# One kernel, an attention block beside a masked feed-forward layer: pipelined key steps, a bias moved into the exp, and a split of the squares

## What was changed

In the cluster stage every second square goes to GpSimd as a product, and the two PSUM tiles are doubled, taken in turn by groups. In the attention stage a step's value matmuls are issued after the next step's score matmul and exp. In the 19 heads with `SLOPES[h] * 448` not over 40, the distance is taken from a fixed query position of the half and not from each query, which the softmax cancels; it is then one value per key and goes into the exp as its bias, straight from PSUM. In those heads VectorE still adds a masked table (`bt2v`, 128 wide) to the first 128 columns of a step on the diagonal, and such a step has two exps. Two small tables are loaded more (16 tiles of 128x128, and 128x32).

```diff
--- before.py
+++ after.py
-                    ps_d = e3.enter_context(nc.psum_tensor("d3pd", [65, 512], F32))
-                    ps_q2 = e3.enter_context(nc.psum_tensor("d3pq", [1, 512], F32))
+                    ps_d2 = [e3.enter_context(
+                        nc.psum_tensor(f"d3pd{i}", [65, 512], F32))
+                        for i in range(2)]
+                    ps_q22 = [e3.enter_context(
+                        nc.psum_tensor(f"d3pq{i}", [1, 512], F32))
+                        for i in range(2)]
...
-                    q_done = [0, 0, 0, 0]
-                    psd_free_ac = 0
-                    psd_free_dv = 0
+                    q_done = [(AC.ch, 0), (PO.ch, 0), (AC.ch, 0), (PO.ch, 0)]
+                    psd_free_ac = [0, 0]
+                    psd_free_dv = [0, 0]
                     for tg in range(16):
+                        ps_d = ps_d2[tg % 2]
+                        ps_q2 = ps_q22[tg % 2]
                         ins = None
                         for kc in range(NKC):
                             s = (tg * NKC + kc) % 4
+                            sqe = AC if s % 2 == 0 else PO
...
-                                   waits=[(DV.ch, b_done[s]),
-                                          (AC.ch, q_done[s])])
+                                   waits=[(DV.ch, b_done[s]), q_done[s]])
...
-                            q_done[s] = AC.op(
-                                "activation", xsq[s][:], xtt[s][:], AF.Square,
-                                waits=[(dsq[s], dsq[s].n),
-                                       (PE.ch, x_done[s])])
+                            if sqe is AC:
+                                q_done[s] = (AC.ch, AC.op(
+                                    "activation", xsq[s][:], xtt[s][:],
+                                    AF.Square,
+                                    waits=[(dsq[s], dsq[s].n),
+                                           (PE.ch, x_done[s])]))
+                            else:
+                                q_done[s] = (PO.ch, PO.op(
+                                    "tensor_tensor", xsq[s][:], xtt[s][:],
+                                    xtt[s][:], ALU.mult,
+                                    waits=[(dsq[s], dsq[s].n),
+                                           (PE.ch, x_done[s])]))
...
                                 waits=[(PE.ch, mpe)])
                         v_done[s] = PE.ch.n
                         vaug_ready = DV.ch.n
+                        steep = SLOPES[h] * 448.0 > 40.0
+                        if not steep:
+                            DV.op("tensor_scalar", biasall[:], basecol[:],
+                                  SLOPES[h], None, ALU.mult,
+                                  waits=[(sq[6], bt_m), (AC.ch, bias_free)])
+                            bias_ready = DV.ch.n
...
                             ilo = 4 * half
                             ihi = ilo + 4
+                            pend_av = None
+
+                            def do_av(kt, exp_m, imin_h):
+                                nonlocal pcnt
+                                ins = None
+                                for i in range(imin_h, ihi):
+                                    ins = PE.raw(
+                                        "matmul", ps_o4[i - ilo][:, 0:129],
+                                        ebuf[kt % 2][:, (i - ilo) * 128:
+                                                     (i - ilo + 1) * 128],
+                                        av[:, kt, :],
+                                        start=(kt == 0), stop=(kt == 2 * i + 1),
+                                        skip_group_check=True,
+                                        waits=(exp_m +
+                                               [(DV.ch, vaug_ready),
+                                                (AC.ch, ps_o_free)]
+                                               if i == imin_h else ()))
+                                return PE.mark(ins)
+
...
-                                           (DV.ch, s_done[p])])
+                                           (DV.ch, s_done_dv[p]),
+                                           (AC.ch, s_done_ac[p])])
                                 mS = PE.mark(ins)
-                                s_done[p] = DV.op(
-                                    "scalar_tensor_tensor", tbuf[p][:, 0:cw],
-                                    btv[:, kt, c0:c0 + cw], SLOPES[h],
-                                    ps_s[p][:, 0:cw], ALU.mult, ALU.add,
-                                    waits=[(PE.ch, mS), (sq[6], bt_m),
-                                           (AC.ch, t_done[p])])
                                 el0 = c0 - ilo * 128
-                                t_done[p] = AC.op(
...
-                                exp_m = t_done[p]
-                                ins = None
-                                for i in range(imin_h, ihi):
...
-                                e_done[eb] = a_done[s] = PE.mark(ins)
+                                has_edge = kt >= 2 * ilo
+                                exp_waits = []
+                                if steep:
+                                    s_done_dv[p] = DV.op(
+                                        "scalar_tensor_tensor", tbuf[p][:, 0:cw],
+                                        btv[:, kt, c0:c0 + cw], SLOPES[h],
+                                        ps_s[p][:, 0:cw], ALU.mult, ALU.add,
+                                        waits=[(PE.ch, mS), (sq[6], bt_m),
+                                               (AC.ch, t_done[p])])
+                                    t_done[p] = AC.op(
+                                        "activation", ebuf[eb][:, el0:el0 + cw],
+                                        tbuf[p][:, 0:cw], AF.Exp,
+                                        waits=[(DV.ch, s_done_dv[p]),
+                                               (PE.ch, e_done[eb])])
+                                    s_done_ac[p] = t_done[p]
+                                    exp_waits = [(AC.ch, t_done[p])]
+                                else:
+                                    bcol = biasall[:, half * 16 + kt:
+                                                   half * 16 + kt + 1]
+                                    if has_edge:
+                                        s_done_dv[p] = DV.op(
+                                            "scalar_tensor_tensor",
+                                            tbuf[p][:, 0:128],
+                                            bt2v[:, kt, :], SLOPES[h],
+                                            ps_s[p][:, 0:128],
+                                            ALU.mult, ALU.add,
+                                            waits=[(PE.ch, mS), (sq[6], bt_m),
+                                                   (AC.ch, t_done[p])])
+                                        t_done[p] = AC.op(
+                                            "activation",
+                                            ebuf[eb][:, el0:el0 + 128],
+                                            tbuf[p][:, 0:128], AF.Exp,
+                                            waits=[(DV.ch, s_done_dv[p]),
+                                                   (PE.ch, e_done[eb])])
+                                        if cw > 128:
+                                            t_done[p] = AC.op(
+                                                "activation",
+                                                ebuf[eb][:, el0 + 128:el0 + cw],
+                                                ps_s[p][:, 128:cw], AF.Exp,
+                                                bias=bcol, scale=1.0,
+                                                waits=[(DV.ch, bias_ready)])
+                                        s_done_ac[p] = t_done[p]
+                                        exp_waits = [(AC.ch, t_done[p])]
+                                    else:
+                                        t_done[p] = AC.op(
+                                            "activation",
+                                            ebuf[eb][:, el0:el0 + cw],
+                                            ps_s[p][:, 0:cw], AF.Exp,
+                                            bias=bcol, scale=1.0,
+                                            waits=[(PE.ch, mS),
+                                                   (DV.ch, bias_ready),
+                                                   (PE.ch, e_done[eb])])
+                                        s_done_ac[p] = t_done[p]
+                                        exp_waits = [(AC.ch, t_done[p])]
+                                if pend_av is not None:
+                                    pkt, pimin, pw = pend_av
+                                    e_done[pkt % 2] = a_done[s] = do_av(
+                                        pkt, pw, pimin)
+                                pend_av = (kt, imin_h, exp_waits)
+                            pkt, pimin, pw = pend_av
```

(73 more changed lines are left out.)

## The program it belongs to

```python
xn = layernorm(x)                                   # x: (4, 2048, 4096)
q, k, v = split(xn @ w_attn + b_attn)               # 32 heads of 128
scores = einsum('bqhd,bkhd->bhqk', q, k) / 128
scores = where(rel <= 0, scores + slopes[h] * rel, -inf)   # rel = k_pos - q_pos
attn = softmax(scores) @ v
a = attn @ w_proj + b_proj
dots = softmax(xn @ centroids.T / 0.1)              # 64 clusters
hits = dots > 0.01
query_sel, row_sel = any(hits, 1), any(hits, 0)[assignments]
f = where(query_sel[:, None] & row_sel[None, :], xn @ weight.T + bias, 0)
out = x + a + f
```

## Where the time went without the edit

| what | value |
|---|---|
| time, median of 3 (lowest, highest) | 7928.58 us (7786.47, 8167.18) |
| the profiled execution, its time | 7826.82 us |
| its span | 7825.3 us |
| busy: PE, DVE, ACT, POOL | 4725.0, 1692.2, 1700.9, 825.8 us |
| 300 to 2520 us (keys, values) | PE busy 1826.75 us, granted clock 0.91 |
| 3320 to 4222 us (cluster stage) | PE 449.78, DVE 381.32, ACT 412.76, POOL 0.83 us, clock 0.70 |
| 4222 to 6450 us (attention) | PE 723.30, DVE 553.85, ACT 483.58 us, clock 0.50 |
| 6450 to 7825 us (output) | PE busy 1019.07 us, clock 0.82 |

### Profiler output for the unedited kernel

One profiled execution on the slowest core, in us unless ns is written; L12 is line 12 of the kernel. 1 busy time (PEld: TensorE's weight loads), 2 busy tenths in 40 slices (PEclk: granted clock), 3 DMA queues, 4 the chain that ended last, 5 costly groups with the idle time before them and its releaser, 6 DMA issues.

```text
span 7825.3 us, 98272 instructions; the slowest of 8 cores (7761.1 to 7825.3 us)
## 1 busy us (share of the span) xinstructions
PE 4725.0 (60%) x20203; PEld 1986.7 (25%) x20203; DVE 1692.2 (22%) x4865; ACT 1700.9 (22%) x3002; POOL 825.8 (11%) x2511
## 2 busy tenths in 40 slices
PE   1248898888889788855543333333333335778777
PEld 1123333333333333311111111111111112333333
DVE  1211111111111011144443222222222221222222
ACT  4720000000000000044442222222222221222222
POOL 0021111111111122200000000000000001111111
PEclk9999998898889899967766555555555557888878
DMA  2432222222222344444544000000000004444444
GB/s 103 145 96 78 75 80 78 78 76 80 78 78 77 115 126 124 123 155 153 157 145 137 17 25 25 25 25 25 17 25 25 25 18 131 137 133 124 135 124 125
DMA packets 877827, 687.34 MB, mean 88 GB/s; under 512 B 104129, under 2 KB 759489, under 8 KB 874177
## 3 DMA queue, kind: packets, MB, share of 16 engines
q1 hardware_dynamic: 854210, 605.54, 26.5%
q0 software_dynamic: 23040, 75.52, 2.7%
HBM read 605.16 MB, written 75.50 MB: 87 GB/s over the span
## 4 chain that ended last, share of the span: by engine, by line
PE 50%; ACT 16%; DVE 12%; issue 10%; DMA 9%; SPq 2%; DVEq 1%; ACTq 1%; POOL 1%; POOLq 0%
PE p2p L87 24%; PE f5a L87 6%; PE f5b L87 6%; DVE a4t L80 5%; ACT a4e L80 5%; PE a4po L87 5%; DMA d3x<-xT_all 4%; PE qp L87 4%; PE a4ps L87 3%; ACT p2o L80 2%; SPq L99 2%; ACT p1dum L80 2%; DMA qw<-w_attn 1%; DVE d3r L80 1%; ACT a4o L80 1%
## 5 line engine op out<-in xcount | busy, mean ns | idle before, releaser
L87 PE MATMUL p2p<-xn_fm,p2b 128*128 128x512 bf16 x8192 | 1928.0, 401 | 253.9 <-POOL p2b L80 244.9
L87 PE MATMUL a4po<-a4a,a4e 128*128 128x129 bf16 x2304 | 371.8, 299 | 1349.9 <-ACT a4e L80 1349.9
L87 PEld LDWEIGHTS p2p<-xn_fm,p2b 128*128 128x128 bf16 x8192 | 832.9, 102 | 1348.7 <-issue 482.5
L87 PE MATMUL f5a<-ofm,f5pb 128*128 128x512 bf16 x2048 | 672.8, 413 | 304.9 <-DVE f5pb L80 129.9
L80 ACT ACTIVATE a4e<-a4t 128x512 bf16<-128x512 f32 (+3 forms) x768 | 401.2, 522 | 1652.7 <-DVE a4t L80 1649.4
L80 DVE SCALAR_TENSOR_TENSOR a4t<-btsb,a4ps 128x512 f32<-128x512 f32 (+3 forms) x768 | 425.8, 554 | 1428.5 <-PE a4ps L87 1421.1
L87 PE MATMUL f5b<-xno,f5fb 128*128 128x512 bf16 x2048 | 667.5, 410 | 1.7 <-POOL f5fb L80 1.6
L80 DVE CAST p2b<-p2w 128x128 bf16<-128x128 f32 x1024 | 232.2, 227 | 1940.4 <-PE p2p L87 1783.1
L87 PEld LDWEIGHTS a4po<-a4a,a4e 128*128 128x128 bf16 x2304 | 197.7, 123 | 1688.0 <-issue 1688.0
L80 ACT ACTIVATE p2o<-p2p,battn 128x512 bf16<-128x512 f32 x256 | 175.9, 687 | 2019.2 <-PE p2p L87 2001.4
L87 PE MATMUL qp<-xno,qb 128*128 128x512 bf16 x2048 | 499.9, 398 | 145.3 <-POOL qb L80 93.6
(11 more groups left out here) (103 smaller groups left out, 2757.1 us busy)
## 6 DMA issues: line engine op xcount, KB each, us to landing
p2w<-w_attn SPq DMA_DIRECT2D x2048, 64.0 KB, 1.9
d3x<-xT_all SPq DMA_DIRECT2D x512, 256.0 KB, 3.4
qw<-w_attn SPq DMA_DIRECT2D x1024, 64.0 KB, 2.0
f5p<-w_proj SPq DMA_DIRECT2D x1024, 64.0 KB, 2.0
f5f<-ffn_wT SPq DMA_DIRECT2D x1024, 64.0 KB, 2.0
p1x<-x_full SPq DMA_DIRECT2D x16, 2048.0 KB, 8.2
p1x<-x_own SPq DMA_DIRECT2D x8, 2048.0 KB, 9.3
k_st<-p2o POOLq DMA_DIRECT2D x32, 512.0 KB, 3.1
```

The lines of the kernel that those rows point to most:

```text
L87: return getattr(self.e, method)(*args, **kw)
```

## On the chip

Change in run time: -10.9%.

The changed kernel takes 0.891 of the time before (95% interval 0.8835 to 0.898), about 11% less; by the profiled execution of before, 7826.82 us, that is about 6970 us. In many executions one half of the cores ran at a lower granted clock and took some per cent longer, in the profiled one cores 0 to 3; the ratio leaves these out, and all rows of after are of core 4, which ran undisturbed after and, but for its output stage, before (span 7825.3 us before, 6907.6 us after).

What follows compares the result with a forecast made beforehand. No engine was taken to bound attention: each step is one chain of score matmul, add, exp and value matmul. Savings of 816, 50 and 70 us, together 936, from 7826 gave about 6890 us, range 6680 to 7100.

Steps and rivals of the forecast that it cites:

- The overlap: Attention stage: two interleaved chains take 1.56 us a step, 47% less; 816 us saved over 32 heads.
- the filling and emptying of the two chains: Attention stage: filling and draining two halves costs about 2.5 us a head, taken off the 28 us saved.
- The add left out: Attention, 19 heads: eight full steps lose VectorE's add and are left to TensorE's 1.22 us; some 50 us saved.
- The clock: Attention stage: a busier TensorE may be granted more than 0.50, as the cluster stage shows 0.70; 70 us allowed.
- the sum for the attention stage: Attention stage: 816 us from overlap, some 50 us from the add, 70 us from the clock; 936 us saved.
- The cluster stage: Cluster stage: half the squares go to GpSimd at 1.2 us each; loads and serial tail stay; nothing counted.
- the way to end slower: Cluster stage: GpSimd's far slower squares hold back VectorE's casts; 3.7 us added by each of 256 gives about 7830 us.
- The doubled PSUM tiles: Cluster stage: the doubled tiles come behind the serial tail in program order anyway; nothing counted.

## Afterwards

### Why the prediction was right in its direction and size, and where it was off

The forecast was 6890 us with a range of 6680 to 7100 us and a chance of 0.95 for faster. The measured ratio of 0.891 gives about 6970 us: inside the range, 80 us above the likeliest case.

**Main cause.** The kernel is faster because two steps of the attention loop now overlap: a step's value matmuls are issued after the next step's score matmul, so a second chain fills the time in which TensorE waited for VectorE and ScalarE. With that order alone, VectorE adding in all heads, attention went from 2193.0 to 1287.1 us, 906 us of the 952 us it gained. With the old order and only the bias in the exp it took 2092.0 us.

**The overlap, forecast 816 us, measured 906 us.** Right in its mechanism, mis-sized in one term. The sum took the chain of value matmuls, score matmul, add and exp, which now serves two steps, as 3.13 us, 1.56 us a step and 47% less than the 2.93 us of before: it counted the four value matmuls with their whole 0.59 us ahead of the score matmul. The rows show the score matmul starting 0.39 us after the first of them (5011.87 and 5012.26 us before; 4681.80 and 4682.19 us after), so the two overlap by 0.20 us. The chain is 2.93 us, the period of a single step before; two steps in it are 1.46 us each, 50% less. On the 60 us that the forecast gave a head's steps this is 2 us a head, an estimated 65 us of the 90 us that the term was short. The rest lies in the filling and emptying of the two chains, set at 2.5 us a head: 30 us less what was measured, 28.3 us a head (906 us over 32), leaves 1.7 us.

**The add left out, forecast 50 us, measured 46 us.** The total was right by luck, by errors that cancel. A full step without the add was taken to be bound by TensorE at 1.22 us, again by adding the two matmul groups, against 1.56 us with the add. In the trace eight value-matmul starts in a row of such a head (5257.28 to 5263.65 us) lie 0.91 us apart on average, and eight in a head with the add (4673.01 to 4682.66 us) 1.38 us apart: 0.47 us gained and not 0.34 us, over the seven gaps 3.3 us a head, or 62 us in 19 heads. The diagonal steps, with two exps each, give some of it back: in the second half of a head they gain nothing (6.32 us with two exps, 5266.69 to 5273.01 us, and 6.38 us with the whole add, 4685.59 to 4691.97 us), and the first half, all diagonal, takes 7.6 us from its first to its last value matmul, against 7.1 us with the add in all heads (means of the late heads that the trace shows whole); the turnovers take about 0.3 us a head more. Without the overlap the same bias is worth 101 us, twice as much: there a full step went from 2.93 to 2.01 us, the add's 0.69 us and its handover gone from a chain that nothing else fills.

**The clock, forecast 70 us, not seen as such.** The argument was that a half-busy TensorE may be granted more than 0.50, because the cluster stage, half busy, shows 0.70. The 13 heads with the add ran at 0.50 with TensorE busy 279 of 520 us, and with the add in all heads the whole stage stayed at 0.50. In the 19 other heads it was 0.58 at 371 of 710 us, and whatever that gave is part of the 46 us. So the 70 us were not there, and the 90 us by which the overlap was short made up for them: that the sum for the attention stage, 936 us, came so near the measured 952 us is luck.

**The cluster stage, forecast no change, measured 65 us slower (971.4 to 1036.5 us).** This is the step of the prediction that failed. It priced GpSimd's square well, 1.2 us against 1.26 us, and then counted nothing for it, on the ground that loads and the serial tail stay. What it named only as the way to end slower, GpSimd holding back VectorE's casts, took place in small: the casts went from 427 to 607 ns, one that starts during a product taking 0.97 us. With the squares back on ScalarE the stage took 968.9 us again, with all casts at 427 ns. With the squares on ScalarE and products on GpSimd that nothing waits for, it took 1025.2 us; in two kernels with the same cluster stage as the changed one but other attention steps it took 1020.7 and 1026.1 us, so the cost is some 50 to 65 us, and how it divides between slow casts and waits for the product stays open. TensorE's granted clock in the stage fell as well, from 0.70 (447 us busy in 890) to 0.64 (488 us in 950), and to 0.67 beside the products that nothing waits for; what part of the cost goes through the longer matmuls no run separates. The Trainium skill, page SBUF — State Buffer, section "Who interferes with whom", says that GpSimd and a VectorE operation in a two-port mode, which a cast can be in, lock each other out of a shared pair of ports, the first to start keeping it for its whole instruction. The trace agrees on who is held back, though not to the last bit: a cast ahead of the product kept its 0.43 us and the product took 1.30 us; where the product started first it took 1.04 us and the pair of casts behind it 1.81 us instead of twice 0.43 us and a gap; and a cast started during a product ended 0.28 us after it, less than its own 0.43 us.

**The doubled PSUM tiles, forecast nothing, measured next to nothing** (968.9 us with them and ScalarE's squares, 971.4 us before). The order of the program suggests a reason, which no run tests by itself: the serial tail of a group stands ahead of the next group's matmuls, so a second tile is not yet wanted.

Core 4's whole span fell by 918 us, 31 us more than its attention and cluster stages account for (952 less 65). That rest is not the change: its output stage took 1276 us before and 1232 us after, while core 6 shows 1234 and 1233 us, and it came to the cluster stage 11 us later.

### What to carry to other kernels

Where an engine takes its work in program order and a step is a chain over three engines, issue the next step's head ahead of this step's tail: a period of 2.93 us held two steps for one. The kernel had two buffers of scores and of exps already, so nothing but the order had to change. After that, taking an engine out of the chain is worth much less (46 us here against 101 us without the overlap), so try the order first. Before work is moved to GpSimd, see what VectorE does in that stretch: 256 products on an otherwise idle GpSimd cost 50 to 65 us here.

### What the runs showed of the hardware that was not expected

- GpSimd's product of 128x512 and a VectorE cast of the same size hold each other up: 0.43 us became 0.97 us for a cast started during a product, and a product took 1.30 us where it started 0.03 us after a cast and 1.04 us where it started ahead of one.
- A like busy share of TensorE came with different clocks: 0.70 in the cluster stage before (447 of 890 us busy), 0.50 in the attention heads with the add (279 of 520 us), 0.58 in those without it (371 of 710 us). In the latter the full clock, 2.4 GHz, shows in the last full steps of a head (1.00 from 5262 to 5265 us), after steps that followed one another with little idle time, and falls back on the diagonal steps, where TensorE waits up to 1.35 us for an exp (0.55 from 5265 to 5290 us):

```profile
5262.00:5265.00 3.00, 1.81 (x15) 0.90 (x15) 0.58 (x2) 1.80 (x4) 0.00 (x0) 1.00 0.00 0
5265.00:5290.00 25.00, 12.18 (x76) 6.51 (x76) 7.15 (x24) 11.32 (x30) 1.07 (x2) 0.55 0.20 64
```
